# Loading Wk and Wq ahead of the third half slab, with the v products among the first units

**Profile.** One profiled execution on the slowest core, in us unless ns is written; L12 is line 12 of the kernel. 1 busy time (PEld: TensorE's weight loads), 2 busy tenths in 40 slices (PEclk: granted clock), 3 DMA queues, 4 the chain that ended last, 5 costly groups with the idle time before them and its releaser, 6 DMA issues.

```text
span 1398.2 us, 27260 instructions; the slowest of 8 cores (1363.9 to 1398.2 us)
## 1 busy us (share of the span) xinstructions
PE 1212.8 (87%) x10234; PEld 911.3 (65%) x10234; DVE 809.0 (58%) x1237; ACT 445.4 (32%) x721; POOL 219.3 (16%) x326
## 2 busy tenths in 40 slices
PE   1396799999897995979999898899997999999894
PEld 0275688888786873857666566566677995555452
DVE  0440004939393947344677778777635553987775
ACT  0000010111000110017676666666631110445454
POOL 4000011101010101010010010100100002555543
PEclk9998999999998997989999999999999999999997
DMA  9899649898989897000030030120164026667677
GB/s 83 125 163 172 109 76 151 146 168 146 169 143 174 140 181 128 1 18 15 13 75 13 12 73 13 40 46 14 38 130 86 14 39 147 206 200 231 196 234 240
DMA packets 81009, 152.67 MB, mean 109 GB/s; under 512 B 13680, under 2 KB 40688, under 8 KB 78704
## 3 DMA queue, kind: packets, MB, share of 16 engines
q0 software_dynamic: 26160, 89.26, 39.9%
q1 hardware_dynamic: 54720, 61.66, 14.7%
HBM read 192.95 MB, written 47.19 MB: 172 GB/s over the span
## 4 chain that ended last, share of the span: by engine, by line
PE 35%; DMA 32%; DVE 16%; issue 11%; ACT 3%; POOL 2%; DVEq 0%; another core or an unknown queue 0%; ACTq 0%; SPq 0%; POOLq 0%
PE pF L564 21%; DMA wqs<-wq 13%; DMA y<-yo 7%; DMA z<-zo 5%; DVE wqk L920 5%; PE pS L596 4%; DMA xT<-xt 3%; DVE sq L1024 3%; PE pF L559 2%; PE pN L627 2%; PE pS L611 2%; ACT yo L874 2%; DVE wr L905 2%; DVE sq L1026 2%; PE pF L720 1%
## 5 line engine op out<-in xcount | busy, mean ns | idle before, releaser
L564 PE MATMUL pF<-w,xT 128*128 128x256 bf16 x6656 | 791.3, 278 | 92.3 <-DMA w<-wt 36.4
L564 PEld LDWEIGHTS pF<-w,xT 128*128 128x128 bf16 x6656 | 649.9, 100 | 215.5 <-issue 129.0
L802 ACT ACTIVATE p<-pS 128x1024 bf16<-128x1024 f32 x256 | 248.1, 1021 | 190.4 <-PE pS L611 188.0
L786 ACT ACTIVATE zo<-pF 128x256 bf16<-128x256 f32 x192 | 74.0, 385 | 457.6 <-PE pF L564 390.6
L920 DVE TENSOR_REDUCE wqk<-wqs 128x64 bf16<-128x2048 bf16 x64 | 144.7, 2280 | 102.5 <-DMA wqs<-wq 102.5
L905 DVE TENSOR_REDUCE wr<-w 128x64 bf16<-128x2048 bf16 x44 | 159.8, 3648 | 55.8 <-DMA w<-wt 54.3
L458 POOL TENSOR_TENSOR row<-tm,row 128x512 bf16<-128x512 f32 x96 | 110.6, 1157 | 111.2 <-DVE tm L1183 72.8
L720 PE MATMUL pF<-w,xT 128*128 128x512 bf16 x512 | 126.1, 382 | 1.1 <-DMA w<-wt 1.1
L874 ACT ACTIVATE yo<-row,nm,rs 128x512 f32<-128x512 bf16 x96 | 74.6, 809 | 78.9 <-DMA y<-yo 76.8
L720 PEld LDWEIGHTS pF<-w,xT 128*128 128x128 bf16 x512 | 50.2, 98 | 58.4 <-issue 3.7
L896 DVE TENSOR_TENSOR w<-w,idm 128x256 bf16<-128x256 bf16 x16 | 4.6, 288 | 139.2 <-DMA w<-wt 138.7
(11 more groups left out here) (119 smaller groups left out, 855.8 us busy)
## 6 DMA issues: line engine op xcount, KB each, us to landing
w<-wt POOLq DMA_DIRECT2D x64, 512.0 KB, 12.1
wqs<-wq POOLq DMA_DIRECT2D x64, 512.0 KB, 9.1
y<-yo SPq DMA_DIRECT2D x96, 256.0 KB, 3.3
xT<-xt POOLq DMA_DIRECT2D x15, 1024.0 KB, 105.0
z<-zo SPq DMA_DIRECT2D x208, 64.0 KB, 3.9
y<-y SPq DMA_DIRECT2D x32, 256.0 KB, 4.0
row<-z SPq DMA_DIRECT2D x16, 448.0 KB, 5.1
row<-z SPq DMA_DIRECT2D x16, 384.0 KB, 4.3
```

Source lines behind the costliest of these rows:

```text
L564: ins = te.matmul(out[:, 0:HW], xT[:, t, c, :], W[SLOT[h]][:, c, :], start=(c == 0), stop=(kind == "z" and c == NCH - 1))
L786: s_ge.inc(sc.activation(m[f"zo{i % 4}"], pF[k % 2][:, 0:HW], AF.Copy))
L802: s_ex.inc(sc.activation(PB[n % 2][:, x * 1024:x * 1024 + 1024], pS[x], AF.Exp, scale=SCALE_Q))
```

**Old kernel.**

- time, median of 3 runs: 1394.28 us (1394.05 to 1399.29)
- the profiled execution's own time: 1399.77 us
- its span on the slowest core (core 4): 1398.2 us
- spans of the 8 cores: 1363.9 to 1398.2 us
- TensorE busy: 1212.8 us (87%)
- VectorE busy: 809.0 us (58%)
- ScalarE busy: 445.4 us (32%)
- GpSimd busy: 219.3 us (16%)
- units with slabs 0 to 11 (L564): 791.3 us busy, idle before them 92.3 us
- Wq sums (L920): 144.7 us busy, 64 of 2280 ns

**Reference program.**

```python
q = einsum('bsD,Ddh->bsdh', x, Wq) + bq        # d: 128, h: 32 heads
k = x @ Wk + bk;  v = x @ Wv + bv              # one head of 128
p = softmax(einsum('bsdh,bse->bsde', q, k) / sqrt(128))    # over e
o = einsum('bsde,bse->bsd', p, v)              # repeated 32 times
x = layernorm(x + o)
ffn = x @ base_W.T + base_b + lora(x)          # 8 experts of rank 16, router softmax
y = layernorm(x + ffn)
```

**Modification.**

- The queue of GpSimd: Wv goes right behind x tile 3, Wk behind the last x tile, then two Wq pieces, and only then slab 2 (W_BEFORE gives the Wq piece before which a slab is loaded). Slabs 3 to 6 go before pieces 7, 20, 32 and 45; slab 7 goes behind the last piece, ahead of slab 8.
- TensorE makes the four groups of v after units 7, 15, 28 and 31 and not after unit 111; ScalarE evicts them there.
- The 112 units ahead of the attention use eight product buffers (za) with a ring of their own; later stores keep four (zo).
- VectorE adds a slab's identity ahead of the Wq piece behind it, where it did so three pieces later; slabs 7 and 8 are treated during the q and k tiles, with the last sum of slab 8 in the attention.
- The semaphores of the rows read back (s_row) are six pairs used in turn, not sixteen.

```diff
@@ -146,7 +147,9 @@
     return next(n for n in range(NSTEP) if START[n + 1] >= e)
 
 
-W_BEFORE = {4: 10, 5: 24, 6: 38, 7: 52}
+W_BEFORE = {2: 2, 3: 7, 4: 20, 5: 32, 6: 45}
+V_AFTER = {7: 0, 15: 1, 28: 2, 31: 3}
+NZA = 8
 W_TILE = {h: (done_step(FINAL[h - 2]) + 2) // 8 + 1 for h in (9, 10, 11, 12)}
 assert max(W_TILE.values()) < T, W_TILE
 SUM_AT = {9: W_TILE[9] + 1, 10: W_TILE[10] + 1}
...
@@ -226,7 +229,9 @@
         at = place(regT + 8192, ("wqk", NCH * 258, BF16), ("wv", NCH * 128, BF16),
                    ("biasqk", 256, F32))
         regV = at
-        at = place(regV, ("vT", NT, BF16), *[(f"zo{i}", HW, BF16) for i in range(4)])
+        at = place(regV, ("vT", NT, BF16))
+        place(at, *[(f"za{i}", HW, BF16) for i in range(NZA)])
+        at = place(at, *[(f"zo{i}", HW, BF16) for i in range(4)])
 
         b1 = place(regT, ("qe0", 2048, BF16), ("qe1", 2048, BF16), ("p0", 2048, BF16),
                    ("p1", 2048, BF16), ("dmask", 2048, BF16),
...
@@ -376,13 +382,14 @@
                 load_w(1)
                 for t in range(2, T):
                     s_x[t].inc(g.dma_start(xT[:, t, :, :], xt_d[t]), 16)
-                s_one.inc(g.memset(wqk[:, :, 256:257], 1.0))
-                load_w(2)
+                    if t == 3:
+                        for half in range(2):
+                            cs = slice(16 * half, 16 * half + 16)
+                            s_wv.inc(g.dma_start(wv[:, cs, :], wv_d[:, cs, :]), 16)
                 for half in range(2):
                     cs = slice(16 * half, 16 * half + 16)
                     s_kv.inc(g.dma_start(wqk[:, cs, 128:256], wk_d[:, cs, :]), 16)
-                    s_kv.inc(g.dma_start(wv[:, cs, :], wv_d[:, cs, :]), 16)
-                load_w(3)
+                s_one.inc(g.memset(wqk[:, :, 256:257], 1.0))
                 for i in range(NQP):
                     for h in W_BEFORE:
                         if W_BEFORE[h] == i:
...
@@ -391,6 +398,7 @@
                         g.wait_ge(s_wqr.h, i - 3)
                     c, half = i // 2, i % 2
                     r_wq.issue(g, m[f"wqs{i % 4}"], wq_d[c, :, half * 2048:half * 2048 + 2048])
+                load_w(7)
                 load_w(8)
 
                 g.wait_ge(s_qe.h, T)
...
@@ -475,8 +483,8 @@
                 def store_z(k):
                     kind, h, t, o = JOBS[k]
                     evicted(sy, k)
-                    r_z.issue(sy, z_d[t * 128:t * 128 + 128, h * HW:h * HW + HW],
-                              m[f"zo{STORE[k] % 4}"])
+                    ring, zo = (r_za, f"za{k % NZA}") if k < NA else (r_z, f"zo{(STORE[k] - NA) % 4}")
+                    ring.issue(sy, z_d[t * 128:t * 128 + 128, h * HW:h * HW + HW], m[zo])
 
                 for k in range(NA):
                     store_z(k)
...
@@ -573,13 +583,10 @@
                                         start=False, stop=True)
                     s_g.inc(ins)
 
-                for k in range(NA):
-                    for c in range(NCH):
-                        mm(k, c)
-
-                te.wait_ge(s_kv.h, 64)
-                for gq in range(4):
+                def values(gq):
                     bank = pN if gq % 2 == 0 else pM
+                    if gq == 0:
+                        te.wait_ge(s_wv.h, 32)
                     if gq >= 2:
                         te.wait_ge(s_ve.h, gq - 1)
                     for c in range(NCH):
...
@@ -587,6 +594,14 @@
                                         xT[:, 4 * gq:4 * gq + 4, c, :],
                                         start=(c == 0), stop=(c == NCH - 1))
                     s_vq.inc(ins)
+
+                for k in range(NA):
+                    for c in range(NCH):
+                        mm(k, c)
+                    if k in V_AFTER:
+                        values(V_AFTER[k])
+
+                te.wait_ge(s_kv.h, 32)
                 te.wait_ge(s_wqr.h, NQP)
                 te.wait_ge(s_one.h, 1)
                 for t in range(T):
...
@@ -780,19 +795,32 @@
             def _(sc):
                 def evict_z(k):
                     sc.wait_ge(s_g.h, k + 1)
-                    i = STORE[k]
-                    if i >= 4:
-                        r_z.landed(sc, i - 4)
-                    s_ge.inc(sc.activation(m[f"zo{i % 4}"], pF[k % 2][:, 0:HW], AF.Copy))
-
-                for k in range(NA):
-                    evict_z(k)
-                sc.wait_ge(s_bv.h, 16)
-                for gq in range(4):
+                    if k < NA:
+                        zo = m[f"za{k % NZA}"]
+                        if k >= NZA:
+                            r_za.landed(sc, k - NZA)
+                    else:
+                        i = STORE[k] - NA
+                        zo = m[f"zo{i % 4}"]
+                        if i == 0:
+                            for x in range(NA - NZA, NA):
+                                r_za.landed(sc, x)
+                        if i >= 4:
+                            r_z.landed(sc, i - 4)
+                    s_ge.inc(sc.activation(zo, pF[k % 2][:, 0:HW], AF.Copy))
+
+                def evict_v(gq):
+                    if gq == 0:
+                        sc.wait_ge(s_bv.h, 16)
                     sc.wait_ge(s_vq.h, gq + 1)
                     bank = pN if gq % 2 == 0 else pM
                     s_ve.inc(sc.activation(vT[:, gq * 512:gq * 512 + 512], bank, AF.Identity,
                                            bias=m["bvc"]))
+
+                for k in range(NA):
+                    evict_z(k)
+                    if k in V_AFTER:
+                        evict_v(V_AFTER[k])
 
                 def expo(n):
                     sc.wait_ge(s_s.h, n + 1)
...
@@ -908,24 +936,22 @@
                 v.memset(m["epsc"], EPS)
                 v.wait_ge(s_bq.h, 16)
                 s_bqr.inc(v.reduce_sum(m["bqc"], m["bqs"], axis=AX.X))
-                for h in range(3):
-                    eye(h)
+                eye(0)
+                eye(1)
+                for h in range(2):
                     for j in range(4):
                         sum_w(h, j)
-                eye(3)
                 for i in range(NQP):
+                    for h in W_BEFORE:
+                        if W_BEFORE[h] == i:
+                            eye(h)
                     c, half = i // 2, i % 2
                     r_wq.landed(v, i)
                     src = m[f"wqs{i % 4}"].rearrange("p (d h) -> p d h", h=32)
                     s_wqr.inc(v.reduce_sum(wqk[:, c, 64 * half:64 * half + 64], src, axis=AX.X))
-                    if i < 4:
-                        sum_w(3, i)
                     for h in W_BEFORE:
-                        x = i - W_BEFORE[h] - 3
-                        if x == 0:
-                            eye(h)
-                        if 1 <= x <= 4:
-                            sum_w(h, x - 1)
+                        if 0 <= i - W_BEFORE[h] < 4:
+                            sum_w(h, i - W_BEFORE[h])
                 v.wait_ge(s_bqk.h, 32)
                 v.wait_ge(s_wqr.h, NQP)
                 for t in range(T):
...
@@ -934,11 +960,17 @@
                                         scalar1=-1.0 / D, scalar2=None, op0=ALU.mult))
                     s_qe.inc(v.tensor_tensor(qk[:, t, :], pS[t % 2][:, 0:256], m["biasqk"],
                                              ALU.add))
-                    if t == 3:
+                    if t == 2:
+                        eye(7)
+                    if t == 10:
                         eye(8)
-                    if t in (4, 7, 10, 13):
-                        sum_w(8, (t - 4) // 3)
+                    if t in (3, 5, 7, 9):
+                        sum_w(7, (t - 3) // 2)
+                    if t in (11, 13, 15):
+                        sum_w(8, (t - 11) // 2)
                 v.wait_ge(s_qe.h, T)
+                for i in range(NA - NZA, NA):
+                    r_za.landed(v, i)
                 v.wait_ge(s_ve.h, 4)
                 v.wait_ge(s_c2.h, 16)
 
...
@@ -1051,6 +1083,7 @@
 
                 prep(0)
                 expand(0, 0)
+                sum_w(8, 3)
                 for a in range(T):
                     if a >= 1:
                         extract(2 * a - 1)
```

More of the change, by code:

```diff
@@ L65, in ahead_order @@
         order += [(0, t), (1, t)]
+    assert len(order) == 24
     order += [(0, t) for t in range(12, 16)]
@@ L310, in build_program @@
         s_id = mk("s_id"); s_bq = mk("s_bq"); s_bqr = mk("s_bqr"); s_scr = mk("s_scr")
-        s_bqk = mk("s_bqk"); s_bv = mk("s_bv"); s_kv = mk("s_kv"); s_one = mk("s_one")
+        s_bqk = mk("s_bqk"); s_bv = mk("s_bv"); s_kv = mk("s_kv"); s_wv = mk("s_wv"); s_one = mk("s_one")
         s_x = [mk(f"s_x{t}") for t in range(T)]
@@ L321, in build_program @@
         r_z = Ring(nc, st, "s_z", 4)
+        r_za = Ring(nc, st, "s_za", NZA)
         s_q = mk("s_q"); s_qe = mk("s_qe"); s_vq = mk("s_vq"); s_ve = mk("s_ve")
@@ L333, in build_program @@
         s_c = mk("s_c"); s_ct = mk("s_ct"); s_ca = mk("s_ca")
```

(14 more changed lines are left out.)

**Forecast.** Two bounds on the q and k products' start: TensorE's own order, and the chain of Wq transfers and sums. 1394 - 44 - 3 + a few for identity waits that go: 1348 us, range 1335 to 1368.

**After the run.** Faster: a run takes 3.4% less time than it did.

The changed kernel takes 1350.24 us (median) where the kernel before, run beside it, takes 1396.32 us: a ratio of 0.9663, 95% interval [0.9628, 0.9697]. Medians count every execution; the ratios leave out the disturbed ones, here one of the changed kernel's four, at 1514.39 us and a granted TensorE clock of 0.81 to 0.83 where the others show 0.97 to 0.98. The profiled execution took 1347.99 us, with spans of 1317.7 to 1346.4 us on the 8 cores; core 0 was the slowest.

A forecast was written before the change was run, and what follows sets the result against it.

The forecast's parts named there:

- 44 us for the earlier start: Start of the q and k products: predicted at about 507 us instead of 551, taking 44 us off the time.
- 3 us for slab 7: First q and k tiles: slab 7, moved behind Wq, lands there and may cost 3 us.
- a few: TensorE's waits for identities: they go with the change, entered in the sum as plus a few us.
- Which bound is the later: Start of the q and k products: Wq ready near 510 us, 80 units ended near 505, start at about 507.
- The transfers: DMA queue up to the last Wq piece: 32 us idle filled, slab 7's 13 us moved behind, Wq 33 to 45 us sooner.
- v into TensorE's waits: TensorE while x arrives: v's 28 us go into product-buffer waits and the lowered clock beside them, given eight buffers.
- Eight product buffers: TensorE's units while x arrives: each waits for a buffer as stores take some 26 us; eight make room for v.
- TensorE's 80 units: TensorE from slab 2 on: slab 2 starts near 211 us as before, the remaining 80 units end near 505.
- The other side of the forecast: First 32 units: Wv and v delay them, and slabs and Wq behind, by 28 us; about 1400 us, slower 0.03.

**Why the prediction was right, and which of its terms were off.**

**The main cause.** The q and k products start at the later of two events: TensorE done with 112 units (one 128-row tile of x by one half slab of base_W each) and v, and VectorE's sum of the last of Wq's 64 pieces. Before, both were late, 536.9 and 551.1 us on the slowest core. The change brings them to 483.4 and 497.3 on its slowest core, and the start from 551.4 to 497.5; on the median core it goes from 540.4 to 493.0, 47 us, and the measured time falls by 46 us, from 1396.3 to 1350.2. Neither half of the change does it alone. With only the queue's part (Wv, Wk and two Wq pieces ahead of slab 2, slab 7 behind Wq, but v at the end and four product buffers) the time was 1365.2 against 1391.6 us, a ratio of 0.9819 [0.9769, 0.9869], and TensorE, done at 514.6 at the latest, was the bound. With only TensorE's part (v among the first units and eight buffers, but queue and identities as before) it was 1383.8 us, a ratio of 0.9947 [0.9923, 0.9970], and TensorE stood 37 to 46 us waiting for Wq. The gains alone, 26 and 8 us, do not add up to 46: each half uncovers the other's wait. The halves are not independent either: TensorE's part alone brought the last Wq sum from 551.1 to 531.2 us, as slab 0's last unit came sooner and let slab 2's load, which stood ahead of Wq in the queue, go out at 174.3 us instead of 193.0 (slowest cores).

**The sum: the hit is partly luck.** The forecast took 44 us for the earlier start and 3 us for slab 7 off 1394 and added "a few" for waits that go: 1348. The last two signs are turned: slab 7's 3 us were a cost and the vanished waits a gain, so its own terms give about 1352. The 44 us were too few for the core they were read from, where the start moved by 54 us. That core belongs to an execution of 1399.8 us, slower than the median of 1396.3, and on the median core the start moved by 47. These errors largely cancel.

**Which bound is the later: not settled by the prediction.** The forecast put Wq's readiness near 510 us and the start at about 507, which cannot both be. In the profile Wq is the later on the slow cores (waits of 14 to 18 us on four of them) and level with TensorE on the others (0.2 to 3.3 us). That is why putting slab 7 back ahead of Wq piece 52 costs time (1361.1 us, the last Wq sum 10 us later) though TensorE's units end where they did.

**The transfers: right in kind, too small in sum.** The forecast was 33 to 45 us sooner, from the 32 us that stood idle between 140 and 210 us and 13 us of slab 7. Measured on the slowest cores: 551.1 to 497.3, 54 us. By bytes moved: from 140 to 210 us 185 GB/s summed over two 35 us stretches became 313, 4.5 MB more, or 28 us at 159 GB/s; slab 7's 2.1 MB are 13 us; from 210 to 490 the rate rose from 155 to 159 GB/s, 1.1 MB or 7 us, which the forecast left out; the first 105 us differ by 0.4 MB, 3 us. That makes 51 of the 54.

**v into TensorE's waits: right, but not mainly into those named.** The forecast put v's 28 us into the waits for product buffers and the lowered clock beside them, once there are eight buffers. On the slowest cores slab 2 starts at 203.8 us with v ahead of it and at 204.0 with v put back at the end; on the median core v costs the units 4 us (481.8 against 477.7). At the end it makes TensorE the bound at 510.5 and the time 1358.5 us. With v at the end and eight buffers TensorE waited 25.5 us from 60 us to slab 2, and 8.5 with v there: 8 us for slab 2, 7 for x and only 2 for buffers were filled. The other 11 us came from the units themselves, which took 118 us there without v and 108 with it; the granted clock was 0.80 from 175 to 210 us and 0.92 up to 105 without v, 1.00 and 0.95 with it. The Trainium skill's "Perfetto Trace Analysis", section Optimization Strategy, says that regimes with different most-contended engines may gain by being interleaved; this trace agrees, with 28 us of matrix work set into a stretch whose DMA share is 0.95 to 1.07, and slab 2 no later on the slowest core.

**Eight product buffers: right, and worth more than room for v.** A 64 KB store issued beside the loads of x took 26.7 us before and 40.3 after in the chain that ended last, but TensorE's waits for buffers fell from 23.3 to 3.0 us. Most of that is the buffers' doing: with the queue as changed and v at the end, they were 17.8 us with four buffers and 5.1 with eight (slowest cores). The Trainium skill's "Trainium Kernel Development and Optimization", section Key Constraints, says that transfers issued from different engines run on the same 16 DMA engines and interleave; the trace fits that, with a median of 20.5 us for a store between 70 and 170 us against 3.9 over the whole kernel before. With four buffers and the rest as changed, slab 0's last unit, and so slab 2's load, came 14 us later (189.6 against 175.1 us, median core). That held back TensorE and Wq by 14 and 7 us, although the time, 1353.9 us, is not clear of the changed kernel's. With four buffers v among the first units costs the median core's units 13 us (496.2 against 483.2 with v at the end), with eight 4: the buffers are what makes the room.

**TensorE's 80 units: mis-sized.** The forecast had slab 2 near 211 us and the units done near 505; they ran from 203.8 to 483.4. They took 297.9 us before and 279.6 after. Of those 18 us, 13.9 were waits for identities (4.65 and 9.20 us), counted as "a few". The other 4 fit the granted clock: behind each of the two waits it stood at 0.50, that is at 1.2 GHz, for some 4 us (383.8 to 388 and 451.8 to 456), and at 1.00 again from 392 and 460; an estimated 5 us by these rows. With TensorE's part alone, its identities as late as before, these waits came to at most 5.0 us on any core, so the later identities alone do not explain them. The forecast's start at 507 rests on this term, and was 10 us late by it; the rest of TensorE's lead went into its wait for Wq.

**Slab 7 beside the q and k tiles: no cost.** The 3 us forecast for it are not there: those products took 59.8 us before and 59.4 after.

**The other side of the forecast did not come.** It was that Wv and v would delay the first 32 units by 28 us. TensorE's waits for x, slab 2 and buffers in that stretch and its faster clock left room for v, as slab 2's start shows.

**What stays open.** Slabs 2 and 3 ahead of Wq cost the median core's last Wq sum 5 us, slab 7 ahead of its end 9 us, but with the queue and the identities all as before it is 33 us later (525.9 against 492.8). The places of slabs 4 to 6 and the late identities, which that run also put back, were not tried apart.

**What to carry to other kernels.**

When two chains meet at one start, write down when each is done, on every core, before adding up gains: the first one shortened only uncovers the other, and a change in two halves can be worth more than the halves. Look for idle transfer time ahead of a load that must wait for a buffer, and put loads into it that need none; look for work without new inputs to fill an engine's waits there. A queue that issues in order passes one load's wait on to all behind it, so what matters last goes last.

**What the runs showed that had not been expected.**

- The 8 cores run the same queue at unequal pace: in the changed kernel the last Wq sum comes between 478.2 and 503.4 us, while TensorE's units end within 478.2 to 486.0. So half the cores are bound by transfers and half by neither clearly; what makes some cores slower was not tried.
- A high DMA share is not a fixed rate: from 175 to 210 us the engines were 0.95 busy at 124 GB/s with slab 2 ahead of Wk and Wq (TensorE's part alone), and 1.07 busy at 162 GB/s in the changed kernel. In the first 4,288 of 5,645 packets in that stretch were under 512 bytes, in the second 2,295 of 4,217: each half of Wk lands in rows of 256 bytes, and the first kernel loads both halves there, the second one. Whether that is the cause was not tried.
- GpSimd's issuing of transfers stood still while x loaded, for 91.5 us, with no wait for another engine that the profile shows:

```profile
172.47 1.16 POOL L391 DMA_DIRECT2D wqk<-wk  x1 [91.51 <-issue]
```

  In the changed kernel Wk's second half and the first two Wq pieces thus went out only from 172.5 us on, slab 2's load at 176.8. Until then it was Wv and Wk's first half, queued among and behind x, that kept the transfers going: the DMA share of 160 to 170 us is 1.16, where it was 0.15 before. In the kernel before, a pause of 20.5 us of this kind stood between the two halves of Wk, behind slab 2's load. What sets it was not tried.
